# Attention ordered by query half: all groups for the first 256 queries, then all for the last

## The chip, the cores and the metric

The program runs on the 8 cores of one Trainium2 chip, each with its own data and no exchange between them. The metric is the device time of one execution in microseconds (us), taken on the slowest core. Five engines work side by side on a core: PE (TensorE, matrix products; PEld is its weight load), DVE (VectorE), ACT (ScalarE), POOL (GpSimd) and SP (SyncE, which here only issues DMAs). They meet through semaphores: an instruction waits until a semaphore has reached a value.

## The reference

Three layers, of which the middle one is the attention that is changed:

```
x = x + 0.5 * ffn(layernorm(x))
x = x + attention(layernorm(x))
x = x + 0.5 * ffn(layernorm(x))

def attention(x):                         # x: 4 sequences of 1024 rows of 512
    Q = (x @ Wq.T + bq)  -> 32 heads of 16 ; K, V = ... -> 8 groups of 16
    Q, K = rope(Q, K)                     # 4 query heads share one K and V group
    w = softmax(Q @ K.T / 4)              # over 1024 keys
    return (w @ V) as rows of 512 @ Wo.T + bo
```

## The kernel before

Two cores share a sequence: each computes K and V for all 1024 rows and the attention of its own 512 queries (TQ). The first layer and the projections come before, the last feed-forward layer after; both stay as they are.

**One group.** The attention goes over the 8 groups, `for n in range(NG)`. For a group there are 16 *row maxima* (`maxima`, L1360): PE multiplies 128 queries of one head by all 1024 keys into one of two buffers `max_ps`, and DVE takes the maximum of each row (L1571). These maxima must then stand as two more rows under the queries `q`, so that the score product subtracts them. They get there by a chain: PE turns them (`turn_maxima`, L1381), ACT copies them out (L1525), POOL splits them into two float16 parts (L1503, L1505), and SP issues four DMAs into `q` (`store_max`, L1322). Only when these have landed may PE start the group's scores.

**Scores.** A group has 8 steps `kc` (128 keys each) of 4 *units*. A unit is one score product of 128 keys by 512 queries of one head (L1387) into one of three `score_ps` banks and one exponential of it on ACT (L1553). After each second unit PE multiplies four heads' probabilities by V (`weigh`, L1396) into `out_ps`. Between the units PE also issues the row maxima of later groups, two per step. `LEAD` says how far they are ahead: 22 maxima stand before the first score product, and the maxima of group n+1 are turned at unit 22 of group n's 32, ten units before its scores.

**Leaving the loop.** When a group is done, ACT copies `out_ps` at unit 5 of the next group (L1532), and two DMAs move the weighted sums to `heads_out` and the softmax sums to `sums` (`move_out`, L1330). Two groups make one of the four chunks c of 128 features. DVE inverts the sums (`invert`, L1579) and POOL multiplies (`scale`, L1490); the first two chunks' inversions stand between the maxima of groups 5 and 7. PE then multiplies by Wo (`project`, L1410; 4 chunks by 4 row blocks s of 128 make 16 products). They write into the banks of `max_ps`, so none can start before the last row maximum. Four of them (`BESIDE`) stand beside the last group's units, twelve after it. Then, block by block, DVE adds the rows and takes statistics (L1584), POOL takes a root (L269), DVE normalises (L1591), PE turns (L1472), ACT and DVE write the two float16 parts (L1560, L1597), and the last layer starts.

**The queues.** Every engine works through its list in the written order. SP's is: load the first queries and the keys; for each of the late projection jobs (`first`, `second`, `LAST_JOB`) store its queries to memory once POOL has made their low part (L406), wait for the store, load them back (L413); `store_max(0)` stands just ahead of LAST_JOB's store; then Wo (L1350), then for each group move_out and store_max. ACT writes LAST_JOB's high part (L375) at unit 8 of group 0.

## Time and profile before

| what | us |
| --- | --- |
| median of 3 runs (lowest, highest) | 594.01 (591.57, 594.10) |
| the profiled execution's own time | 594.23 |
| its span, on core 5, the slowest | 592.1 |
| spans of all eight cores | 578.2 to 592.1 |
| PE busy in it | 524.4 (89%) |
| DVE busy | 416.1 (70%) |
| ACT busy | 325.1 (55%) |
| POOL busy | 122.4 (21%) |

The profile is of the slowest core. The attention lies between about 272 and 501 us of it. A line of a timeline gives the start in us, the time it covers, the engine, the line of the code, what is written from what, how many instructions are merged (x4), and in brackets how long the engine was idle before and what ended that. PEclk is the clock that PE was granted, as a share of full speed.

### The profile page before, as it was taken

To read this page: it belongs to the slowest core of one execution; us is meant where nothing else is said; L and a number is where in the kernel's file an instruction comes from. 1 tells how busy PE (TensorE), PEld (TensorE's weight loads), DVE (VectorE), ACT (ScalarE), POOL (GpSimd) and SP (SyncE) were. 2 spreads that over 40 slices of the span, in tenths; PEclk is the share of its full clock that TensorE was granted. 3 is DMA by queue.
4 is the path that set the end of the run, shared out by engine and by line. 5 is a ranking of instruction groups with operands and counts; after the bars stand their busy time and mean duration, and the time that the engine had idled before them with its cause. 6 is when DMAs were issued, how large, how long until landed. Compare 5 with 4: busy or idle time off the path is not lost. (4 is left out here: it accounts for less than half of the span.)

```text
span 592.1 us, 8680 instructions; the slowest of 8 cores (578.2 to 592.1 us)
## 1 busy us (share of the span) xinstructions
PE 524.4 (89%) x3158; PEld 204.5 (35%) x3158; DVE 416.1 (70%) x690; ACT 325.1 (55%) x599; POOL 122.4 (21%) x121
## 2 busy tenths in 40 slices
PE   1487888988989999996989999999989995999997
PEld 0243333433434455572211222222222232444443
DVE  2999999999999755322488899999996027222223
ACT  4567757757765302111105899988979742333331
POOL 0502323323323321111225200010011012122222
PEclk9999999999999999998555899999999997899999
DMA  7422345222200100005440400000000000000001
GB/s 210 129 70 60 84 124 163 75 70 71 82 28 0 37 0 2 28 27 114 69 106 10 117 20 19 20 2 19 19 19 2 19 19 0 1 0 2 0 2 71
DMA packets 17898, 28.28 MB, mean 48 GB/s; under 512 B 2232, under 2 KB 6712, under 8 KB 17852
## 3 DMA queue, kind: packets, MB, share of 16 engines
q1 hardware_dynamic: 17856, 27.73, 16.6%
q8 instruction: 25, 0.41, 0.3%
q14 instruction: 17, 0.14, 0.1%
HBM read 22.15 MB, written 3.41 MB: 43 GB/s over the span
## 5 line engine op out<-in xcount | busy, mean ns | idle before, releaser
L1571 DVE TENSOR_REDUCE at_neg_max<-at_max_ps 128x1 f32<-128x1024 f32 x128 | 148.3, 1213 | 26.6 <-PE at_max_ps L1371 26.0
L1553 ACT ACTIVATE at_probs<-at_score_ps 128x512 f32<-128x512 f32 x256 | 138.9, 596 | 24.9 <-PE at_score_ps L1387 20.6
L1371 PE MATMUL at_max_ps<-scratch,at_q 48*128 48x512 f16 x256 | 89.2, 436 | 8.9 <-DVE at_neg_max L1571 6.0
L1387 PE MATMUL at_score_ps<-at_q,scratch 50*128 50x512 f16 x256 | 83.2, 397 | 1.2 <-DMA at_q<-at_max_parts 1.2
L1396 PE MATMUL at_out_ps<-at_probs,v 128*32 128x256 f32 x1024 | 82.1, 400 | 0.7 <-ACT at_probs L1553 0.4
L877 POOL TENSOR_TENSOR scratch<-scratch 128x512 f32<-128x512 f32 x30 | 48.3, 1611 | 128.4 <-ACT scratch L806 128.4
L933 PE MATMUL f_up_ps<-late,wt 128*128 128x512 f16 x256 | 60.4, 379 | 10.2 <-DVE scratch L621 10.2
L933 PE MATMUL f_gate_ps<-late,wt 128*128 128x512 f16 x256 | 62.0, 386 | 2.4 <-DVE late L610 1.5
L1110 DVE SCALAR_TENSOR_TENSOR f_h<-f_up_ps,hr_factor,f_gate 128x512 f32<-128x512 f32 x16 | 12.0, 751 | 47.2 <-PE f_up_ps L1161 47.2
L643 DVE SCALAR_TENSOR_TENSOR early<-early 128x512 bf16<-128x512 bf16 x48 | 43.2, 900 | 0.0
L1396 PEld LDWEIGHTS at_out_ps<-at_probs,v 128*32 128x32 f32 x1024 | 21.4, 109 | 52.0 <-issue 26.6
L907 PE MATMUL f_total_ps<-early,f_group 128*128 128x512 bf16 x48 | 19.9, 414 | 21.9 <-ACT early L779 17.0
L933 PEld LDWEIGHTS f_up_ps<-late,wt 128*128 128x128 bf16 x256 | 24.0, 97 | 43.6 <-issue 17.1
L1387 PEld LDWEIGHTS at_score_ps<-at_q,scratch 50*128 50x128 f16 x256 | 17.0, 94 | 57.4 <-ACT at_probs L1553 46.7
L933 PEld LDWEIGHTS f_gate_ps<-late,wt 128*128 128x128 bf16 x256 | 24.9, 99 | 33.9 <-issue 3.8
L802 ACT CAST f_h_hi<-scratch 128x512 f16<-128x512 f32 x16 | 9.9, 618 | 48.4 <-DVE scratch L621 48.4
L1579 DVE RECIPROCAL w_qkv<-w_qkv 128x128 f32<-128x128 f32 x16 | 14.3, 925 | 30.5 <-DMA w_qkv<-at_out 30.5
L770 ACT ACTIVATE early<-early 128x512 bf16<-128x512 f32 x48 | 29.9, 622 | 8.2 <-DMA early<-units 7.6
L1161 PE MATMUL f_gate_ps<-scratch,wt 128*128 128x512 f16 x128 | 31.9, 395 | 1.7 <-PEq L1227 1.7
L940 PE MATMUL f_out_ps<-wt,scratch 128*128 128x512 bf16 x128 | 31.7, 379 | 0.0
L1161 PE MATMUL f_up_ps<-scratch,wt 128*128 128x512 f16 x128 | 31.2, 388 | 0.0
L774 ACT ACTIVATE late<-early 128x512 bf16<-128x512 f32 x48 | 29.7, 619 | 0.0
(160 smaller groups left out, 760.5 us busy)
## 6 DMA issues: line engine op xcount, KB each, us to landing
early<-units SPq DMA_DIRECT2D x48, 256.0 KB, 2.6
rows<-x SPq DMA_DIRECT2D x2, 1024.0 KB, 11.4
w_qkv<-w_qkv_t SPq DMA_DIRECT2D x1, 1536.0 KB, 8.6
q_rows<-late SPq DMA_DIRECT2D x12, 128.0 KB
at_q<-q_rows SPq DMA_DIRECT2D x8, 192.0 KB, 3.4
scratch<-k_rows SPq DMA_DIRECT2D x2, 672.0 KB, 10.4
late<-w_o_t SPq DMA_DIRECT2D x1, 1024.0 KB, 6.8
late<-at_out SPq DMA_DIRECT2D x8, 128.0 KB, 2.7
```

The lines of the kernel that those rows point to most:

```text
L643: nc.vector.scalar_tensor_tensor(out=diff[:, u % 2, :], in0=scl[:, u % SCALES, :], scalar=LEAST, in1=mag[:, u % MAGS, :], op0=ALU.max, op1 ...
L770: nc.scalar.activation(mag[:, u % MAGS, :], raw[:, u % RAW, :], ACT.Abs).then_inc(mags, 1)
L774: nc.scalar.activation(sgn[:, u % SIGNS, :], raw[:, u % RAW, :], ACT.Sign).then_inc(sgns, 1)
L877: nc.gpsimd.tensor_tensor(sqsum[:, t, :], before, sq[:, r % SQ, :], ALU.add).then_inc(accs, 1)
L933: last = nc.tensor.matmul(ps[:], wt[:, gate_up_unit(c, n), d, :], part[:, t, d, :], start=(d == 0 and part is xt_hi), stop=(d == DC - 1 an ...
L940: last = nc.tensor.matmul((out0_ps, out1_ps)[t][s][:], part[t][:, place(t, c), s * P:(s + 1) * P], wt[:, project_unit(c)].rearrange("p c n ...
L1161: last = nc.tensor.matmul(ps[:], wt[:, gate_up_unit(c, n), d, :], part[:, d, :], start=(d == 0 and part is xt_hi), stop=(d == DC - 1 and p ...
L1371: done = nc.tensor.matmul(max_ps[m % 2][:, half * QB:(half + 1) * QB], q[held, n, j // SLOTS, c * P:(c + 1) * P], k[held, n, half * QB:(ha ...
L1387: nc.tensor.matmul(score_bank((n, unit))[:], k[held, n, kc * P:(kc + 1) * P], q[held, n, j // SLOTS, :], start=True, stop=True, tile_posit ...
L1396: last = nc.tensor.matmul(out_ps[2 * HD * j:2 * HD * (j + 1), cols], v[:, kc, n].rearrange("p d o -> p (d o)"), probs[:, kc % PBUF, j, col ...
L1553: nc.scalar.activation(probs[:, kc % PBUF, ORDER[i], :], score_bank((n, unit))[:], ACT.Exp, scale=HD ** -0.5).then_inc(exps, 1)
L1571: nc.vector.tensor_reduce(neg_max[:, n % 2, column:column + 1], max_ps[m % 2][:], AX.X, ALU.max, negate=True).then_inc(maxed, 1)
```

## The change

A step of the outer loop is now an *item* w, 16 of them: group `w % 8`, and query half `w // 8`. Items 0 to 7 are all groups for the first 256 queries, items 8 to 15 all groups for the last. An item has 8 row maxima and 16 units in 4 steps p. A unit is still one product of 512 columns, but these are 256 queries of two heads, and a step covers two blocks of 128 keys. Two items fill `out_ps` and are copied out together, by four DMAs of half the size. The turning of the maxima is now at unit 6 of 16, again ten units ahead, with 14 maxima before the first score product. One item's maxima are a 4 x 256 block (before, 16 x 128 for a group), turned in two pieces. Inversions and scalings all stand behind the last row maximum. Six projection products stand beside the last item; then come the other eight for which the sums are there, the turning of row blocks 0 and 1, the last two products, and blocks 2 and 3.

```diff
@@ -1196,24 +1196,45 @@
 RING = 3
 PBUF = 4
-SU = KC * GH
-MU = GH * TQ // P
+HALVES = 2
+ITEMS = NG * HALVES
 QB = TQ
-TURN_KC = 5
...
-MAXIMA = MU // KC
-LEAD = MU - TURN_KC * MAXIMA
...
-TURN_UNIT = TURN_KC * GH + 2
...
-ORDER = (0, 2, 1, 3)
-UNITS = [(2 * (u // 8) + 1 - u % 2, u // 2 % 4) for u in range(MU)]
-BESIDE = 4
+QH = TQ // HALVES
+STEPS = KC // 2
+SU = STEPS * 4
+MU = GH * QH // P
+CH = QH // P
+TURN_STEP = 1
+MAXIMA = MU // STEPS
+LEAD = MU - TURN_STEP * MAXIMA
+TURN_UNIT = TURN_STEP * 4 + 2
+UNITS = [(2 * (u // 4) + 1 - u % 2, u // 2 % CH) for u in range(MU)]
+def item_of(w):
+    return w % NG, w // NG
+def unit_of(p, i):
+    return 2 * p + i % 2, i // 2
+BESIDE = (DC - 1) * CH
 LAST_JOB = len(JOBS) - 1
 MAX_DMAS = 2 * SLOTS
-OUT_DMAS = 2
+OUT_DMAS = 4
...
+PRODUCTS = [(c, s) for half in range(HALVES) for c in range(DC) for s in range(half * CH, (half + 1) * CH)]
+def scaled_before(c, s):
+    return (s // CH * DC + c) * CH + s % CH
...
@@ -1254,7 +1275,7 @@
         made_ps = {j: score_ps[1 + j % 2] for j in range(EARLY_JOBS + 1, len(JOBS))}
         swapped_ps = out_ps
-        turn_ps = score_ps + [out_ps]
+        turn_ps = proj_ps[0:CH] + [score_ps[s][:] for s in range(SUB - CH)]
...
-                        sp.dma_start(q[row:row + 1, n], max_parts[slot * (MU // SLOTS):(slot + 1) * (MU // SLOTS), n % 2, r, :]
-                                     ).then_inc(max_in[n % 2], 16)
-            def move_out(n):
-                sp.wait_ge(out_copied, n + 1)
-                group = slice(n % 2 * (GH * HD), (n % 2 + 1) * (GH * HD))
-                for first, dst in enumerate((heads_out, sums)):
-                    sp.dma_start(dst[group, n // 2, :], out[first:P:2, n % 2, :]).then_inc(out_moved[n % 2], 16)
+                        sp.dma_start(q[row:row + 1, n, :, half * QH:(half + 1) * QH],
+                                     max_parts[slot * (GH // SLOTS):(slot + 1) * (GH // SLOTS), w % 2, r, :]
+                                     ).then_inc(max_in[w % 2], 16)
+            def move_out(pair):
+                half, c = divmod(pair, DC)
+                sp.wait_ge(out_copied, pair + 1)
+                for g in range(2):
+                    group = slice(g * (GH * HD), (g + 1) * (GH * HD))
+                    for first, dst in enumerate((heads_out, sums)):
+                        sp.dma_start(dst[group, c, half * QH:(half + 1) * QH], out[first:P:2, pair % 2, g * QH:(g + 1) * QH]
+                                     ).then_inc(out_moved[pair % 2], 16)
...
-            for n in range(NG):
-                if n > 0:
-                    move_out(n - 1)
-                if n + 1 < NG:
-                    store_max(n + 1)
-            move_out(NG - 1)
+            for w in range(ITEMS):
+                if w > 0 and w % 2 == 0:
+                    move_out(w // 2 - 1)
+                if w + 1 < ITEMS:
+                    store_max(w + 1)
+            move_out(PAIRS - 1)
...
-            def turn_maxima(n):
-                pe.wait_ge(maxed, n * MU + MU)
-                wait_bank(pe, ("max", n))
-                nc.tensor.transpose(score_bank(("max", n))[0:MU, 0:P], neg_max[:, n % 2, :], ident).then_inc(m_turned, 1)
-            def scores(n, kc, i):
-                unit, j = kc * GH + i, ORDER[i]
...
+            def scores(w, p, i):
+                (n, half), (kc, slot) = item_of(w), unit_of(p, i)
+                use = (w, p * 4 + i)
+                wait_bank(pe, use)
+                held = rows_of(slot, WITH_MAX)
+                nc.tensor.matmul(score_bank(use)[:].rearrange("k (h t) -> k h t", t=QH), k[held, n, kc * P:(kc + 1) * P],
+                                 q[held, n, :, half * QH:(half + 1) * QH], start=True, stop=True,
                                  tile_position=(held.start, 0)).then_inc(s_done, 1)
...
             def project(step):
-                c, s = divmod(step, SUB)
-                pe.wait_ge(scaled, c * SUB + s + 1)
-                if s == 0:
-                    if c == 0:
-                        pe.wait_ge(w_o_in, 16)
-                        pe.wait_ge(maxed, NG * MU)
+                c, s = PRODUCTS[step]
+                pe.wait_ge(scaled, scaled_before(c, s) + 1)
+                if step == 0:
...
+                    for i in range(4):
...
+                        step = (w - (ITEMS - 1)) * 2 * STEPS + p * 2 + i // 2
+                        if i % 2 == 0 and 0 <= step < BESIDE:
+                            project(step)
                         if i % 2 == 0:
                             continue
-                        if kc == 0 and n > 0:
-                            weigh(n - 1, KC - 1, i // 2)
-                        elif kc == 1 and i == 3:
-                            after(pe, out_copied, n)
-                            weigh(n, 0, 0)
-                            weigh(n, 0, 1)
-                        elif kc >= 2:
...
+                        if p == 0 and w > 0:
+                            weigh(w - 1, STEPS - 1, i // 2)
+                        elif p == 1 and w % 2 == 0:
+                            if i == 3:
+                                after(pe, out_copied, w // 2)
...
+                        elif p > 0:
+                            weigh(w, p - 1, i // 2)
             for part in range(2):
-                weigh(NG - 1, KC - 1, part)
-            for step in range(BESIDE, DC * SUB):
-                project(step)
-            for s in range(SUB):
+                weigh(ITEMS - 1, STEPS - 1, part)
+            def turn(s):
                 pe.wait_ge(normed, s + 1)
                 for c in range(DC):
                     last = nc.tensor.transpose(turn_ps[s][:, subtile(c)], xn[:, s, subtile(c)], ident)
                 last.then_inc(turned, 1)
+            for step in range(BESIDE, DC * SUB - CH):
+                project(step)
+            for s in range(CH):
+                turn(s)
+            for step in range(DC * SUB - CH, DC * SUB):
+                project(step)
...
-            for n in range(NG):
-                h = n % 2
-                if n >= 5 and n % 2 == 1:
-                    for s in range(SUB):
-                        scale((n - 5) // 2, s)
-                if n == 1:
+            for w in range(ITEMS):
+                h = w % 2
+                pool.wait_ge(m_copied, w + 1)
+                nc.gpsimd.tensor_copy(max_parts[:, h, 0, :], max_rows[:, h, :]).then_inc(m_high, 1)
+                pool.wait_ge(m_high, w + 1)
+                nc.gpsimd.tensor_tensor(max_parts[:, h, 1, :], max_rows[:, h, :], max_parts[:, h, 0, :],
+                                        ALU.subtract).then_inc(m_split, 1)
+                if w == 1:
                     pool.wait_ge(bias_o_in, 16)
                     for s in range(SUB):
                         nc.gpsimd.tensor_tensor(rows[:, s, :], rows[:, s, :], bias_o[:], ALU.add).then_inc(biased, 1)
-                pool.wait_ge(m_copied, n + 1)
...
-                if n == 0:
+                if w == 0:
...
-            for c in (DC - 2, DC - 1):
-                for s in range(SUB):
-                    scale(c, s)
-            for s in range(SUB):
+            for c, s in PRODUCTS[:-CH]:
+                scale(c, s)
+            for s in range(CH):
+                projections.root(pool, NSUB + s)
+            for s in range(CH, SUB):
+                scale(DC - 1, s)
+            for s in range(CH, SUB):
                 projections.root(pool, NSUB + s)
...
-            for n in range(NG):
+            for w in range(ITEMS):
                 for unit in range(SU):
-                    kc, i = divmod(unit, GH)
+                    p, i = divmod(unit, 4)
                     if i == 0:
-                        after(act, pv_done, n * KC + kc + 1 - PBUF)
-                    if unit == GH + 1 and n > 0:
-                        copy_output(n - 1)
-                    if unit == 2 * GH and n == 0:
+                        after(act, pv_done, w * STEPS + p + 1 - PBUF)
+                    if unit == 5 and w % 2 == 0 and w > 0:
+                        copy_output(w // 2 - 1)
+                    if unit == 8 and w == 0:
                         projections.high(act, LAST_JOB)
-                    act.wait_ge(s_done, n * SU + unit + 1)
-                    nc.scalar.activation(probs[:, kc % PBUF, ORDER[i], :], score_bank((n, unit))[:], ACT.Exp,
+                    act.wait_ge(s_done, w * SU + unit + 1)
...
-                    if unit == TURN_UNIT and n + 1 < NG:
-                        copy_maxima(n + 1)
-            copy_output(NG - 1)
+                    if unit == TURN_UNIT and w + 1 < ITEMS:
+                        copy_maxima(w + 1)
...
-            for m in range(NG * MU):
-                n, u = m // MU, m % MU
-                if u % 2 == 0 and u // 2 < SUB and n >= 5 and n % 2 == 1:
-                    invert((n - 5) // 2, u // 2)
+            for m in range(ITEMS * MU):
                 maxima(m)
-            for s in range(SUB):
-                invert(DC - 2, s)
+            for c, s in PRODUCTS[:-CH]:
+                invert(c, s)
             dve.wait_ge(biased, SUB)
-            for s in range(SUB):
+            for s in range(CH):
+                add_rows(s)
+            for s in range(CH):
+                normalise(s)
+            for s in range(CH):
+                low_part(s)
+            for s in range(CH, SUB):
                 invert(DC - 1, s)
-            add_rows(0)
-            for s in range(1, SUB):
+            for s in range(CH, SUB):
                 add_rows(s)
-                normalise(s - 1)
-                if s >= 2:
-                    low_part(s - 2)
-            normalise(SUB - 1)
-            for s in range(SUB - 2, SUB):
+            for s in range(CH, SUB):
+                normalise(s)
+            for s in range(CH, SUB):
                 low_part(s)
```

PE at the place where the first scores start and the second maxima are turned (square is the identity matrix, `at_max_ps` the row-maxima products, `at_score_ps` scores or turned maxima). First the kernel before, then the changed one:

```order
L1381 MATMUL at_score_ps<-square,at_neg_max 16x128
L1371 MATMUL at_max_ps<-scratch,at_q 128x512 x10
L1387 MATMUL at_score_ps<-at_q,scratch 128x512
L1371 MATMUL at_max_ps<-scratch,at_q 128x512
L1387 MATMUL at_score_ps<-at_q,scratch 128x512
```

```order
L1410 MATMUL at_score_ps<-square,at_neg_max 4x128 x2
L1399 MATMUL at_max_ps<-scratch,at_q 128x512 x10
L1418 MATMUL at_score_ps<-at_q,scratch 128x512
L1399 MATMUL at_max_ps<-scratch,at_q 128x512
L1418 MATMUL at_score_ps<-at_q,scratch 128x512
```

The same five row maxima (ten products) stand between the first turning and the first score; a turning is now two instructions, and there are 16 of them instead of 8.

SP from the second late job on (`at_q<-q_rows` loads queries, `q_rows<-late` stores LAST_JOB's, `late<-w_o_t` is Wo, the copy buffer `at_out` is now a part of `late`). Before, then changed:

```order
L413 DMA at_q<-q_rows 48x4x512 x2
L1322 DMA at_q<-at_max_parts 1x8x128 x4
L406 DMA q_rows<-late 8x16x512 x3
L413 DMA at_q<-q_rows 48x4x512 x2
L1350 DMA late<-w_o_t 128x4x512
L1322 DMA at_q<-at_max_parts 1x8x128 x4
L1330 DMA late<-at_out 64x512
L1330 DMA w_qkv<-at_out 64x512
L1322 DMA at_q<-at_max_parts 1x8x128 x4
```

```order
L413 DMA at_q<-q_rows 48x4x512 x2
L1344 DMA at_q<-at_max_parts 1x2x256 x4
L406 DMA q_rows<-late 8x16x512 x3
L413 DMA at_q<-q_rows 48x4x512 x2
L1376 DMA late<-w_o_t 128x4x512
L1344 DMA at_q<-at_max_parts 1x2x256 x8
L1355 DMA late<-late 64x256
L1355 DMA w_qkv<-late 64x256
L1355 DMA late<-late 64x256
L1355 DMA w_qkv<-late 64x256
L1344 DMA at_q<-at_max_parts 1x2x256 x8
```

The order is the same, but the second `store_max`, which used to serve unit 32, now serves unit 16, and still stands behind LAST_JOB's store and load and Wo.

DVE behind the last row maximum, in the changed kernel (`w_qkv` holds the softmax sums):

```order
L1614 TENSOR_REDUCE at_neg_max<-at_max_ps 128x1 x128
L1621 RECIPROCAL w_qkv<-w_qkv 128x128 x14
L1626 TENSOR_TENSOR rows<-rows,at_max_ps 128x512
L260 BN_STATS small<-rows 128x6
L262 BN_AGGR small<-small 128x2
L264 TENSOR_SCALAR small<-small 128x1
L1626 TENSOR_TENSOR rows<-rows,at_max_ps 128x512
L260 BN_STATS small<-rows 128x6
L262 BN_AGGR small<-small 128x2
L264 TENSOR_SCALAR small<-small 128x1
L1633 TENSOR_SCALAR scratch<-rows,small 128x512 x2
L1639 TENSOR_TENSOR scratch<-at_max_ps,scratch 128x4x128 x2
```

Eight inversions that stood between the row maxima have moved behind them; the two inversions of the last item's sums stand behind all of the rows above, the low parts of blocks 0 and 1 (L1639) among them.

## Rows read from the trace of the kernel before

**Rows 1.** Cores: span, and mean granted clock of PE.

```profile
core 0: 579.4 us, clock 0.962
core 5: 592.1 us, clock 0.948
```

**Rows 2.** Timeline of DVE in mid-attention.

```profile
348.58 12.87 DVE L1571 TENSOR_REDUCE at_neg_max<-at_max_ps 128x1 f32<-128x1024 f32 x11
```

**Rows 3.** Timeline of PE, first scores and a group's turn.

```profile
298.65 1.04 PE L1371 MATMUL at_max_ps<-scratch,at_q 48*128 48x512 f16 x4
...
316.24 0.63 PE L1387 MATMUL at_score_ps<-at_q,scratch 50*128 50x512 f16 x1
...
339.67 0.39 PE L1387 MATMUL at_score_ps<-at_q,scratch 50*128 50x512 f16 x1 [0.20 <-DMA at_q<-at_max_parts]
...
352.25 0.28 PE L1381 MATMUL at_score_ps<-square,at_neg_max 128*16 128x128 f32 x1
352.46 0.39 PE L1387 MATMUL at_score_ps<-at_q,scratch 50*128 50x512 f16 x1
...
358.42 0.39 PE L1387 MATMUL at_score_ps<-at_q,scratch 50*128 50x512 f16 x1 [0.25 <-DMA at_q<-at_max_parts]
```

**Rows 4.** Timeline of SP's queue.

```profile
305.55 0.80 SPq L413 DMA_DIRECT2D at_q<-q_rows  x2
311.94 2.72 SPq L1322 DMA_DIRECT2D at_q<-at_max_parts  x4
323.23 1.91 SPq L406 DMA_DIRECT2D q_rows<-late  x3
...
328.54 0.44 SPq L1350 DMA_DIRECT2D late<-w_o_t  x1
...
354.49 2.76 SPq L1322 DMA_DIRECT2D at_q<-at_max_parts  x4
...
391.97 2.75 SPq L1322 DMA_DIRECT2D at_q<-at_max_parts  x4
...
413.37 2.75 SPq L1322 DMA_DIRECT2D at_q<-at_max_parts  x4
```

**Rows 5.** Timeline of ACT.

```profile
321.36 0.62 ACT L375 CAST late<-late 128x512 f16<-128x512 f32 x1
...
353.37 0.25 ACT L1525 ACTIVATE at_max_rows<-at_score_ps 16x128 f32<-16x128 f32 x1
...
362.08 9.38 ACT L1553 ACTIVATE at_probs<-at_score_ps 128x512 f32<-128x512 f32 x17
```

**Rows 6.** Instructions of a tile: ns of one, least/median/most.

```profile
L1503 POOL CAST at_max_parts<-at_max_rows x8: 279/280/281, 311.1 to 452.7; 16x128 f16<-16x128 f32 x8
L1505 POOL TENSOR_TENSOR at_max_parts<-at_max_rows,at_max_parts x8: 415/416/416, 311.5 to 453.1; 16x128 f16<-16x128 f32 x8
```

**Rows 7.** POOL's groups by width: busy us, mean ns; idle before.

```profile
L1490 POOL TENSOR_TENSOR late<-late,w_qkv 128x128 f32<-128x128 f32 x16 | 7.1, 452 | 44.6 <-DVE w_qkv L1579 44.6
L355 POOL TENSOR_TENSOR late<-late,tables 128x512 f32<-128x512 f32 x5 | 6.3, 1262 | 12.6 <-ACT late L340 7.2 <-POOLq L468 5.4
```

**Rows 8.** SP's issues by line: ns of one, least/median/most.

```profile
L1322 SPq DMA_DIRECT2D at_q<-at_max_parts x32: 624/642/691, 311.9 to 455.6; - x32
L1336 SPq DMA_DIRECT2D scratch<-anchor x4: 272/347/423, 271.9 to 276.5; - x4
```

**Rows 9.** Timeline behind the last scores.

```profile
480.71 10.57 PE L1410 MATMUL at_max_ps<-late 128*128 128x512 f32 x24
484.83 3.39 DVE L1579 RECIPROCAL w_qkv<-w_qkv 128x128 f32<-128x128 f32 x4 [30.47 <-DMA w_qkv<-at_out]
...
500.59 0.69 DVE L1597 TENSOR_TENSOR scratch<-at_out_ps,scratch 128x512 f16<-128x512 f32 x1 [0.36 <-ACT scratch L1560]
```

**Rows 10.** PE by stretch: busy of each engine, PEclk, DMA.

```profile
316.20:337.00 20.80, 20.80 (x154) 4.65 (x152) 16.98 (x16) 15.17 (x30) 6.75 (x7) 0.68 0.31 89
```

140 lines of the change are left out of this document (74 added, 66 removed).

## The prediction

> **What bounds the kernel now.** I read the spans of the cores first, then the timelines of DVE and PE in the attention, then SP's queue, ACT and POOL around one turning of maxima, and the stretch behind the last scores.
>
> Core 5 sets the time with 592.1 us, while core 0 needs 579.4 [rows 1]. Its lower mean clock is the difference, and the 12.7 us arise ahead of the attention's steady part, so core 5 is the one to follow.
>
> In the steady part DVE is the bound. Its row maxima stand without a gap, 11 of them in 12.87 us, 1.17 each [rows 2]; from one store_max to the second after it two groups pass in 391.97 - 354.49 = 37.48 us [rows 4], which is 32 times 1.171. A step with two maxima thus takes 2.34 us. The reader is to see one more thing here: PE has no reserve against the chain of the maxima. It turns them at 352.25 and starts the next group's scores at 358.42, and waits 0.20 and 0.25 us for the DMA ahead of 339.67 and 358.42 [rows 3]. From group start to turning are 12.58 us, the chain takes 6.17, together 18.75: as long as DVE's 16 maxima, 18.74. The chain just fits.
>
> After the last maximum ACT is the bound: 17 exponentials take 9.38 us [rows 5], 0.55 each, 2.21 a step.
>
> **The change, part by part.** S0, S1 are the starts of the first scores of items 0 and 1.
>
> *The start.* Only 8 maxima must be ready before the first turning. The eighth stands in the four products at 298.65 [rows 3], so it is turned at about 301 and split at about 303. But SP's list keeps store_max(0) behind the load of the second job, issued at 305.55 and over at 306.35 [rows 4]. From the first issue of a store_max to the scores it is 358.42 - 354.49 = 3.93 us [rows 3, 4]. So S0 = 306.4 + 3.9 = 310.3, against 316.24 [rows 3]: 5.9 us earlier.
>
> *Item 1.* It now needs its maxima at unit 16, and SP issues them behind LAST_JOB's store, load and Wo. These hang on ACT's high part at unit 8 (321.36, [rows 5]), then POOL's low part, the store at 323.23, its landing, and Wo at 328.54, over at 328.98 [rows 4]. From the first scores to SP free are 12.74 us, and no instruction of it changes. So SP is free at 323.0, and S1 = 327.0. Between S0 and S1 lie 16.7 us. PE needs 11 to 15 for item 0 (the first eight steps took 339.67 - 316.24 = 23.4 [rows 3], the low clock [rows 10] in the earlier ones), so it waits 2 to 5 us and the DMA chain sets S1. In the kernel before the same unit 16 comes four steps ahead of 339.67, at 330.1. Of the 5.9 us, 3.1 are left.
>
> *The inversions.* Eight of them stood between the maxima and cost DVE 413.37 - 391.97 - 18.74 = 2.66 us twice [rows 4] (once inside that interval, once for the next chunk). They now stand behind the last maximum, where DVE has nothing to do: -5.3. POOL's scalings move with them and are hidden there too.
>
> *Maxima beside more steps.* With 14 instead of 22 ahead, 57 steps instead of 53 carry maxima, at 2.34 instead of 2.21: +0.5. *Two more products beside the last item.* One takes 10.57 / 12 = 0.88 us [rows 9]. The cost is between 0 (hidden under ACT) and 1.8; PE has little room in a step, so I take 1.5.
>
> *The chain of the maxima.* This decides. There are 16 items, and an item lasts only 8 x 1.171 = 9.37 us for DVE. The two maxima that a turning needs are reduced by about 3.2 us after the start of an item (0.65 for their products, two reductions, 0.2 to PE, as in [rows 3]). The old chain of 6.17 on top gives 9.37: again a fit with nothing to spare, but now every stage of the chain is longer and is passed twice as often.
> - PE: a second turning, 352.46 - 352.25 = 0.21 us [rows 3].
> - ACT: 4 x 256 instead of 16 x 128. The copy of 128 columns takes 0.25, an exponential of 512 takes 0.55 [rows 5]; 128 more columns are 0.10.
> - POOL: widths of 128 and 512 take 452 and 1262 ns [rows 7], so 128 more columns add 0.27 to the subtraction. 16 partitions take about what 128 do (415 against 452 [rows 6, 7]), so fewer partitions give nothing back. For the cast (280 ns) no wider row exists: between 0 and 0.27, I take 0.13.
> - SP: four issues of 642 ns [rows 8], with a new shape. The nearest rows are the same line at 642 and the two-row anchors at 347. I take 642, because source and target stay in the same memory and the engine's work is the same line; the other end is the first rival.
>
> The sum is 0.71 us. It is not hidden: PE stands at the wait in order, and behind it stand this item's maxima products, for which DVE would then wait. Items 1 to 14 feed the starts of 2 to 15: 14 x 0.71 = +9.9. In the seven even items among them ACT also copies `out_ps` (about 0.5 us) at unit 5, just ahead of unit 6 and of the copy of the maxima. There ACT has about 0.3 us of room, so +0.16 each, +1.1. SP's four move_out issues (about 2.3 us) fit into the time until the split, so they add nothing; without that room they would add up to 0.5 us each.
>
> *Behind the last scores.* Before, from 480.71 to the end of the last low part at 501.28 [rows 9] are 20.6 us. Now: eight products 7.0, the two turnings until 8.3, ACT's copy and the two low parts until 9.8. Only then come the last two inversions (their DMAs landed at about 5), until 11.5, scaling and two products until 13.0, rows and statistics until 15.8, root, normalising, turning, copy and low part until 19.8. Half of what the new order could bring is lost because the low parts stand ahead of the inversions: -0.8.
>
> **Sum.** -3.1 - 5.3 + 0.5 + 1.5 + 9.9 + 1.1 - 0.8 = +3.8 us on the profiled execution's 594.2, which is 598.0. The median of the runs lies 0.2 below that execution: 597.8.
>
> **Rivals.**
>
> *Cheaper issues.* The row that moves is now 2 pieces of 256 instead of 8 of 128, and the anchors, also two rows, take 347 ns [rows 8]. Four issues would be 1.2 us shorter, more than the 0.71. Then DVE is the bound, but not at 9.37: after each turning PE has only one maximum queued, and the doubled weigh in even items makes DVE wait about 0.5, in odd ones 0.15. That is 14 x 0.33 = 4.6 in place of 11.0, and S1 comes 2.4 earlier: 3.8 - 11.0 + 4.6 - 2.4 = -5.0, 589. Against it: all 32 issues of this line lie in 624 to 691 ns. Half the saving would give about 590, so this is close to a switch. The Trainium skill ("DMA: Bandwidth & Descriptors", section "Why a DMA increments its semaphore by 16 and not by 1") says that such a transfer is spread over the largest number of engines up to 16 that divides the slowest dimension of both sides; by it the new form goes over 2 engines instead of 8. If the issue time follows that number, the time is this rival's 589; if not, it is the sum's 597.8. No row of this trace separates the two.
>
> *The chain is hidden altogether*, because landing and cast are short and PE gets ahead: without the 11.0 it is -7.2, 587. Against it speak the two waits of 0.20 and 0.25 [rows 3], which show no reserve.
>
> *The clock falls again, which makes it slower still.* Between 316.2 and 337.0 PE had 0.68 of its clock [rows 10], and eight steps took 339.67 - 316.24 = 23.4 us [rows 3] instead of 18.7, 4.7 more. PE's new wait ahead of S1 is 2 to 5 us of standing still. If the clock drops to 1.2 GHz there and stays for as long, 4.7 us come on top: 602.5. For it: this stretch stood at the low level already. Against it: the waits of 0.2 us change nothing. The Trainium skill ("TensorE: Matmul & The Clock Gate", "HAM oscillation — how this bites in real kernels") says that waits on DMAs between bursts of products bring the clock down again. By that rule this rival's 602.5 would be the time; the trace of before has no such wait in mid-attention to test it.
>
> **How the numbers follow.** The sum 0.45, cheaper issues 0.30, hidden chain 0.10, clock 0.15. About 0.5% (3 us, 591 to 597) is what a measurement of this kernel can tell from no change. The sum's own range is 594 to 601, from the cast's bounds (0 to 0.27, fourteen times, -1.8 and +2.0) and the two products. A quarter of it is within 0.5%, and so is a tenth of the cheaper issues, with some of the rest. That gives faster 0.36, same 0.18, slower 0.46. The range goes from 587.5 to 603.
>
> **What would show it.** After: S0 5 to 6 us earlier; ahead of item 1 a PE wait of 2 to 5 us, released by the DMA; store_max to store_max about 10.1 to 10.3 us instead of 9.4, with PE waiting about 0.7 us for `at_q<-at_max_parts` at each item start and DVE idle with it; the subtraction about 0.68 us; the last inversions behind the low parts. I am wrong if the issues of store_max take 0.35 to 0.5 us, if the items follow each other at 9.4 us, or if PE's clock is low in items 1 and 2.

## The result, and the profile after

The changed kernel takes 600.33 us (median of 4 runs, 596.76 to 600.99) against 593.36 for the kernel before (591.57 to 594.10): a ratio of 1.0125, 95% interval 1.0092 to 1.0157. That is 7.4 us slower by the ratio. The forecast was +3.8. The profiled execution took 600.27 us, 6.0 more than the one before.

First the spans of its cores (span, mean granted clock of PE):

```profile
core 0: 590.0 us, clock 0.959
core 4: 589.7 us, clock 0.956
core 6: 597.4 us, clock 0.946
core 7: 598.4 us, clock 0.948
```

In the kernel before, six of the eight cores needed 578 to 579, the slowest 592.1 [rows 1]. So a typical core has lost 12 us, and the slowest one, which alone counts, 6. The slowest cores are again those that reach the attention late (cores 6 and 7 have their first scores 6 to 8 us behind the others), and the change costs them least, as the next rows show. From here core 7 of after is held against core 5 of before.

SP's queue and PE in the first two items of the changed kernel (start, time covered, idle before and what ended it):

```profile
305.37 2.47 SPq L1344 DMA_DIRECT2D at_q<-at_max_parts  x4
...
321.71 0.80 SPq L413 DMA_DIRECT2D at_q<-q_rows  x2
322.55 0.44 SPq L1376 DMA_DIRECT2D late<-w_o_t  x1
323.04 16.93 SPq L1344 DMA_DIRECT2D at_q<-at_max_parts  x8
```

```profile
309.40 0.58 PE L1418 MATMUL at_score_ps<-at_q,scratch 50*128 50x512 f16 x1 [3.19 <-DMA at_q<-at_max_parts]
312.89 0.59 PE L1410 MATMUL at_score_ps<-square,at_neg_max 128*4 128x128 f32 x2
328.82 0.61 PE L1418 MATMUL at_score_ps<-at_q,scratch 50*128 50x512 f16 x1 [7.38 <-DMA at_q<-at_max_parts]
334.76 0.43 PE L1410 MATMUL at_score_ps<-square,at_neg_max 128*4 128x128 f32 x2
...
341.06 0.39 PE L1418 MATMUL at_score_ps<-at_q,scratch 50*128 50x512 f16 x1
```

The first scores start 6.8 us earlier than at 316.24 [rows 3]. PE then finishes item 0 and stands still for 7.38 us, because the maxima of item 1 are issued only at 323.0. Item 1 starts at 328.82, which is 1.3 earlier than unit 16 before (330.1 in the prediction). And the wait costs clock. These are stretches of core 7 (busy time and count of each engine; behind them the granted clock, DMA share and GB/s):

```profile
322.00:328.00 6.00, 0.00 (x0) 0.00 (x0) 0.22 (x1) 0.00 (x0) 1.10 (x1) 0.72 0.87 222
328.00:334.00 6.00, 5.18 (x32) 1.00 (x36) 2.50 (x3) 2.69 (x6) 0.00 (x0) 0.50 0.06 22
334.00:340.00 6.00, 5.85 (x62) 1.31 (x54) 5.28 (x5) 4.88 (x11) 1.05 (x2) 0.93 0.01 2
```

PE had come to 0.85 between 316 and 322. While it does nothing, the clock falls to the lower of the two levels (0.50, 1.2 GHz), and the first half of item 1, until about 334.8, runs there: the item takes 12.24 us (328.82 to 341.06) where the steady ones take 9.9. Core 0 runs the same course 7.5 us earlier (PE, then the clock of two stretches):

```profile
321.28 0.61 PE L1418 MATMUL at_score_ps<-at_q,scratch 50*128 50x512 f16 x1 [7.74 <-DMA at_q<-at_max_parts]
```

```profile
310.00:316.00 6.00, 3.54 (x40) 0.81 (x36) 4.33 (x4) 3.80 (x8) 5.60 (x6) 1.00 0.36 109
316.00:322.00 6.00, 0.72 (x4) 0.13 (x4) 0.00 (x0) 0.02 (x1) 0.00 (x0) 0.51 0.67 193
```

It had reached 1.00 and falls just as far, to 0.51 and 0.50 from 316 to 328. The wait is as long as core 7's; what differs is the kernel before. There core 0 was at 1.00 from 316 on, core 5 only from about 330; units 0 to 15 took 12.6 us on core 0 and 14.0 on core 5, units 16 to 31 8.3 and 9.5. After, both cores need 19.3 to 19.4 us up to item 1, and 12.9 and 12.2 for it. Core 0 also gained only 4.1 us at the first scores (306.07 to 301.97) where core 7 gained 6.8. So at the start of item 2 core 0 is 7.2 us behind the kernel before (334.16 against 326.99), and core 7 only 1.4. The Trainium skill's section on HAM oscillation ("TensorE: Matmul & The Clock Gate") says that waits on DMAs between bursts of products bring the clock down; this trace agrees (1.00 to 0.51 in a wait of 7.74 us).

In the steady part DVE no longer works without gaps. DVE, then PE and ACT, around an even item's turning:

```profile
366.18 1.23 DVE L1614 TENSOR_REDUCE at_neg_max<-at_max_ps 128x1 f32<-128x1024 f32 x1 [0.60 <-PE at_max_ps L1399]
367.72 17.51 DVE L1614 TENSOR_REDUCE at_neg_max<-at_max_ps 128x1 f32<-128x1024 f32 x15 [0.31 <-PE at_max_ps L1399]
```

```profile
364.48 0.38 PE L1410 MATMUL at_score_ps<-square,at_neg_max 128*4 128x128 f32 x2 [0.26 <-DVE at_neg_max L1614]
364.79 0.39 PE L1418 MATMUL at_score_ps<-at_q,scratch 50*128 50x512 f16 x1
364.80 0.39 PE L1399 MATMUL at_max_ps<-scratch,at_q 48*128 48x512 f16 x1
365.72 0.39 PE L1418 MATMUL at_score_ps<-at_q,scratch 50*128 50x512 f16 x1 [0.54 <-ACT at_probs L1596]
365.73 0.39 PE L1399 MATMUL at_max_ps<-scratch,at_q 48*128 48x512 f16 x1
366.04 1.07 PE L1430 MATMUL at_out_ps<-at_probs,v 128*32 128x256 f32 x16
```

```profile
364.59 0.58 ACT L1574 COPY late<-at_out_ps 128x512 f32<-128x512 f32 x1
365.05 1.10 ACT L1596 ACTIVATE at_probs<-at_score_ps 128x512 f32<-128x512 f32 x2
```

PE has waited for DVE before the turning, so no maximum is queued behind it. ACT copies `out_ps` at that moment, its exponentials come late, unit 7 waits 0.54 us for a score bank, and the maximum's product waits behind it: 0.60 on DVE. Then the doubled `weigh` (16 products, 1.07) gives the 0.31. Sixteen maxima (18.74) and 0.91 make the 19.65 us that a pair of items takes. The first pair takes 20.34. There SP's last issue of move_out took 1.53 us (346.68) instead of 0.58, store_max behind it came late, and item 3 waits:

```profile
351.82 0.39 PE L1418 MATMUL at_score_ps<-at_q,scratch 50*128 50x512 f16 x1 [0.62 <-DMA at_q<-at_max_parts]
```

The wait of 0.7 us for the maxima's DMAs that I forecast at each item is not there. PE, SP and PE's weight load at an odd item's turning and the next start:

```profile
374.79 0.38 PE L1410 MATMUL at_score_ps<-square,at_neg_max 128*4 128x128 f32 x2
...
377.60 2.36 SPq L1344 DMA_DIRECT2D at_q<-at_max_parts  x4
...
381.04 0.09 PEld L1418 LDWEIGHTS at_score_ps<-at_q,scratch 50*128 50x128 f16 x1 [0.60 <-DMA at_q<-at_max_parts]
```

From the turning to the next item it is 6.26 us, where the chain had 6.17 before. The weight load waits 0.60 us for the DMA where it otherwise idles 0.41, about the 0.2 us of before, and DVE does not stop. Each stage is longer as forecast (cast 386 ns, subtraction 660, PE and ACT about 0.1 each), and the first issue comes 2.81 us behind the turning instead of 2.24. But from the first issue to the scores it is 3.45 instead of 3.93; the four issues take 2.36 us instead of 2.76.

The last item and what follows on PE:

```profile
471.55 0.39 PE L1418 MATMUL at_score_ps<-at_q,scratch 50*128 50x512 f16 x1
471.86 1.12 PE L1443 MATMUL at_max_ps<-late 128*128 128x512 f32 x2
472.92 0.39 PE L1418 MATMUL at_score_ps<-at_q,scratch 50*128 50x512 f16 x1
473.24 0.64 PE L1430 MATMUL at_out_ps<-at_probs,v 128*32 128x256 f32 x8
473.81 0.39 PE L1418 MATMUL at_score_ps<-at_q,scratch 50*128 50x512 f16 x1
...
488.78 7.13 PE L1443 MATMUL at_max_ps<-late 128*128 128x512 f32 x16
```

With a product of Wo (an `L1443` line above), two units take 473.81 - 471.55 = 2.26 us; without one 1.11. A product beside costs 1.15, behind the scores 7.13 / 8 = 0.89. Before, the first three also stood 2.26 apart; the prediction's 0.88 was the price of the ones behind.

The last products start at 488.78, 8.1 us later than before (480.71, [rows 9]). From there to the end of the last low part (508.41) are 19.6 us, 1.0 less than before.

### The profile page after: what moved, and what is told of

Same layout as the page of the kernel before. It is cut to its first block and busy times, and to the rows that moved or that the text cites. A ratio compares the mean times of both kernels' runs of the same rounds, so it can differ in the third digit from the quotient of the medians.

```text
span 598.4 us, 8829 instructions; the slowest of 8 cores (589.7 to 598.4 us)
## 1 busy us (share of the span) xinstructions
PE 517.3 (86%) x3182; PEld 202.7 (34%) x3182; DVE 418.3 (70%) x690; ACT 327.0 (55%) x607; POOL 133.3 (22%) x137
## 5 line engine op out<-in xcount | busy, mean ns | idle before, releaser
L1614 DVE TENSOR_REDUCE at_neg_max<-at_max_ps 128x1 f32<-128x1024 f32 x128 | 149.9, 1220 | 43.9 <-PE at_max_ps L1399 42.7
L1399 PE MATMUL at_max_ps<-scratch,at_q 48*128 48x512 f16 x256 | 86.0, 422 | 3.2 <-DMA at_q<-q_rows 2.1
L1430 PE MATMUL at_out_ps<-at_probs,v 128*32 128x256 f32 x1024 | 83.5, 406 | 0.4 <-ACT at_probs L1596 0.4
L1538 POOL CAST at_max_parts<-at_max_rows 4x256 f16<-4x256 f32 x16 | 6.2, 386 | 128.2 <-ACT at_max_rows L1567 128.2
```

Of the source, the lines that this page charges most:

```text
L1399: done = nc.tensor.matmul(max_ps[m % 2][:, half * QB:(half + 1) * QB], q[held, n, j // SLOTS, first:first + P], k[held, n, half * QB:(half ...
L1430: last = nc.tensor.matmul(out_ps[2 * HD * j:2 * HD * (j + 1), cols], v[:, kc, n].rearrange("p d o -> p (d o)"), probs[:, p % PBUF, part, j ...
L1614: nc.vector.tensor_reduce(neg_max[:, w % 2, c, column:column + 1], max_ps[m % 2][:], AX.X, ALU.max, negate=True).then_inc(maxed, 1)
```

## The experiments

"Changed" below is the changed kernel. Its profiled core 7 is the measure for traces, its ratio 1.0125 for times. Every ratio is to the kernel before, with its 95% interval in brackets; a gain "by the ratio" is the difference of two such ratios, and it carries 2 to 3 us of uncertainty. The first four runs weigh where the time went; the others undo one thing each; the last ones put things together.

**Wo's load behind the second store_max**

```diff
-            sp.dma_start(w_o, w_o_t...).then_inc(w_o_in, 16)
             for w in range(ITEMS): ...
                     store_max(w + 1)
+                if w == 0:
+                    sp.dma_start(w_o, w_o_t...).then_inc(w_o_in, 16)
```

> The changed kernel, with Wo's load moved behind the second store_max in SP's list. In the changed kernel SP issues Wo's 1 MB at 322.55 and store_max(1) at 323.04, and the scores of item 1 start at 328.82, 5.8 us later, where other store_max take about 3.6. Theory 1 (the four small transfers are held up by Wo's megabyte in the DMA engines): the issue moves 0.5 us forward, the landing takes 3.6 us again, item 1 starts at about 326.1, so 2.7 us are gained, and a little more if the clock falls less. Theory 2 (the landing is slow for another reason, for instance because PE starts cold): only the 0.5 us of the issue. Against the kernel before: 1.0080 by theory 1, 1.0115 by theory 2.

Measured 597.22 us, ratio 1.0091 (1.0069 to 1.0113). Its core 4, which starts late as core 7 does, has the first scores at 310.03:

```profile
326.83 0.60 PE L1419 MATMUL at_score_ps<-at_q,scratch 50*128 50x512 f16 x1 [4.20 <-DMA at_q<-at_max_parts]
```

Item 1 starts 2.0 us earlier, and that is all of the gain by the ratio (2.0 us; the intervals overlap, so the trace carries this one). From first issue to scores it is now 326.83 - 322.94 = 3.9 us, as the prediction had it; behind Wo's load it was 328.82 - 323.04 = 5.8. The four small DMAs shared the engines with 1 MB in flight. The PE wait of 4.2 that is left lies in the forecast range of 2 to 5.

**Both first store_max ahead of the last job's store**

```diff
                     store_max(0)
+                    store_max(1)
                 heads.store(sp, j)
...
-                if w + 1 < ITEMS:
+                if 0 < w and w + 1 < ITEMS:
                     store_max(w + 1)
```

POOL makes that job's low part behind the second split for it, and later items store as before.

> The changed kernel, with the second store_max directly behind the first in SP's list, and on POOL the split of item 1's maxima ahead of LAST_JOB's low part. The wait of 7.4 us ahead of item 1 then has no cause: the maxima of item 1 are copied out at 314.6 and can be split and stored by about 319.7, before PE is done with item 0 at about 321. Theory 1 (this wait also brought the clock down for item 1, which took 12.2 us instead of 9.9): item 1 starts near 321.5, 7.3 us earlier, and itself takes 2.3 less, together 9.6 us less than the changed kernel, about 590.5, ratio to before 0.995. Theory 2 (the clock falls at that place anyway, wait or no wait): only the 7.3 us or less, ratio about 1.000. LAST_JOB's queries come some 3 us later, but are needed only for the maxima of item 6, which PE issues in item 4.

Measured 591.01 us, ratio 0.9998 (0.9963 to 1.0033): 7.5 us back. That is the figure of theory 2, and theory 1's 0.995 is outside. Core 7 (first scores 309.65) issues the first move_out at 336.50 instead of 344.85 and has this clock:

```profile
322.00:328.00 6.00, 5.84 (x64) 1.54 (x62) 5.82 (x6) 5.50 (x12) 1.44 (x3) 1.00 0.35 86
328.00:334.00 6.00, 4.56 (x50) 1.11 (x48) 4.68 (x5) 4.33 (x9) 0.00 (x0) 1.00 0.53 181
```

PE's 7.38 us ahead of item 1 are gone, and with them the second fall of the clock. So the mechanism is theory 1's, though the time is not: the first move_out comes 8.35 us earlier, and a part of the gain is lost again in a wait of 1.44 us ahead of item 2, at 332.71. Its store_max is issued at 327.93 and takes 4.8 us to the scores, behind Wo's load issued at 324.83. This is the largest single cause: the place of one store_max in SP's list is worth as much as the whole net loss.

**ACT's copy of one column** (the attention's result is left out)

```diff
-                nc.scalar.copy(out[:, n % 2, :], out_ps[:]).then_inc(out_copied, 1)
+                nc.scalar.copy(out[:, n % 2, 0:1], out_ps[:, 0:1]).then_inc(out_copied, 1)
```

> The changed kernel, but ACT copies only one column of the 512 of out_ps when a pair of items is done; the other 511 columns of the attention's result are left out, the semaphores and the DMAs stay. Two theories of what makes an item last 9.9 us instead of 9.37. Theory A, the one on record in the prediction: the chain of the maxima (turning, copy, split, four DMAs) is longer than the item allows, and ACT's copy of out_ps costs only 0.16 in the even items: 1.1 us gained over all. Theory B, formed from the trace of the changed kernel: DVE starves only in even items, 0.60 us behind the turning because ACT's copy of out_ps delays the exponential of unit 5, whose bank unit 7 and its row maximum need, and 0.31 at the doubled weigh. Then the 0.60 shrinks to about 0.3 as in odd items or nothing, and a pair of items takes 19.0 to 19.3 instead of 19.65: 2.5 to 4.2 us gained, plus 0.4 a pair for ACT where it is the bound.

Measured 597.65 us, ratio 1.0082 (1.0054 to 1.0110). DVE at an even turning:

```profile
386.50 1.22 DVE L1614 TENSOR_REDUCE at_neg_max<-at_max_ps 128x1 f32<-128x1024 f32 x1 [0.18 <-PE at_max_ps L1399]
```

The 0.60 has become 0.18, and a pair takes 19.22 instead of 19.65. The last two move_out, too, are 23.83 apart instead of 24.25. That is 0.43 seven times, 3.0 us (2.6 by the ratio), inside theory B's range (2.5 to 4.2) and three times theory A's 1.1.

**The cast of the maxima twice**

```diff
-                nc.gpsimd.tensor_copy(max_parts[:, h, 0, :], ...).then_inc(m_high, 1)
+                for again in range(2):
+                    nc.gpsimd.tensor_copy(max_parts[:, h, 0, :], ...).then_inc(m_high, 1)
...
```

> The changed kernel, but POOL makes the cast of every item's maxima twice, which lengthens the chain of the maxima by 0.39 + 0.08 = 0.47 us and touches nothing else on the way. Theory A (the chain sets the item's length): each of items 1 to 14 gets 0.47 longer, +6.6 us, ratio to before about 1.024. Theory B (DVE's starving in even items sets it, the chain has room): the starts of the odd items, which PE reaches about 0.7 us after their maxima have landed, do not move; the starts of the even items have hardly any room and may give up to 0.47 each, so between 0 and 3.3 us, ratio 1.0125 to 1.018.

Measured 604.10 us, ratio 1.0220 (1.0182 to 1.0259). By time alone this is nearer to theory A. In the trace of core 3 the wait of PE for the DMAs, seen until now only in the first pair, comes in every pair:

```profile
381.66 0.39 PE L1418 MATMUL at_score_ps<-at_q,scratch 50*128 50x512 f16 x1 [0.57 <-DMA at_q<-at_max_parts]
```

A pair takes 20.25, 0.60 more for the 0.94 that two chains grew. About 0.45 of it falls on the even items' starts, where DVE now stands idle for that long, and 0.15 on the odd ones'. So theory B was right on where the room is, and its range (up to 3.3 us) was a little short: six pairs are 3.6 us. Of the 5.6 us by the ratio the trace thus accounts for 3.6. The chain had no room at the even starts and about 0.3 us at the odd ones. It does not set the pace of the changed kernel, but it stands right behind what does.

**Turning at unit 2**

```diff
-TURN_STEP = 1
+TURN_STEP = 0
```

> The maxima of the next item are turned at unit 2 instead of 6, and 16 maxima instead of 14 stand ahead of the first score; the chain of maxima has 14 units instead of 10. Theory A (the chain paces the items): its 6.3 us then fit with over 1 us to spare, an item takes 9.4, a pair 18.75 instead of 19.65, so 6 to 7 us less than the changed kernel, ratio to before about 1.001 to 1.002. Theory B (DVE runs dry behind the even turning, because ACT's copy and the doubled weigh hold PE's maxima back): the copy at unit 5 and the doubled weigh at unit 7 are still there, DVE still waits 0.3 to 0.6 in even items, a pair takes 19.1 to 19.4, 2 to 3.5 us less, ratio about 1.007 to 1.009. If the earlier turning instead holds PE back for a maximum that is not yet reduced, a pair stays at 19.65 or more.

Measured 601.72 us, ratio 1.0151 (1.0110 to 1.0192): neither theory. A pair takes 19.73, as in the expectation's last case, but for another reason. SP and PE of core 3:

```profile
387.28 0.53 SPq L1355 DMA_DIRECT2D late<-late  x1
...
389.09 0.58 SPq L1355 DMA_DIRECT2D w_qkv<-late  x1
389.71 9.84 SPq L1344 DMA_DIRECT2D at_q<-at_max_parts  x8
```

```profile
384.06 0.38 PE L1410 MATMUL at_score_ps<-square,at_neg_max 128*4 128x128 f32 x2
...
393.28 0.39 PE L1418 MATMUL at_score_ps<-at_q,scratch 50*128 50x512 f16 x1 [0.48 <-DMA at_q<-at_max_parts]
```

The maxima are turned four units earlier, but their store_max stands behind move_out in SP's list, which waits for ACT's copy at unit 5 and then takes four issues. It leaves at 389.71, 5.65 us after the turning. Neither theory had SP's queue in it.

**The same with store_max ahead of move_out**

```diff
             for w in range(ITEMS):
+                if w + 1 < ITEMS:
+                    store_max(w + 1)
                 if w > 0 and w % 2 == 0:
                     move_out(w // 2 - 1)
-                if w + 1 < ITEMS:
-                    store_max(w + 1)
```

> As the run with the turning at unit 2, and SP issues each even item's store_max ahead of move_out instead of behind it. Theory D: with the turning at unit 2 the maxima's DMAs stood behind ACT's copy at unit 5 and four issues of move_out, so PE waited 0.48 us for them at the odd starts and the earlier turning gained nothing. Then that wait goes, DVE idles only 0.26 a pair behind the doubled weigh, a pair takes 19.0 to 19.1 instead of 19.73, 4 to 5 us less than that run, ratio 1.007 to 1.009. Theory A2 (the queue is nothing, PE cannot place its products earlier): a pair stays at 19.7, ratio 1.015.

Measured 595.90 us, ratio 1.0037 (1.0010 to 1.0064), better than theory D's 1.007 to 1.009. SP and DVE of core 6:

```profile
364.71 2.36 SPq L1344 DMA_DIRECT2D at_q<-at_max_parts  x4
367.12 0.53 SPq L1355 DMA_DIRECT2D late<-late  x1
...
386.01 5.75 DVE L1614 TENSOR_REDUCE at_neg_max<-at_max_ps 128x1 f32<-128x1024 f32 x5 [0.26 <-PE at_max_ps L1399]
392.12 12.85 DVE L1614 TENSOR_REDUCE at_neg_max<-at_max_ps 128x1 f32<-128x1024 f32 x11 [0.37 <-PE at_max_ps L1399]
```

A pair takes 19.17, 0.56 less. What I had not counted is the first pair, 19.18 instead of 21.04. From the first move_out to the seventh that makes 4.5 us (119.7 to 115.2). With the copy three units away from the turning, a pair stands 0.43 above DVE's 18.74 instead of 0.91, 0.26 of it in one wait.

**No products beside the last item**

```diff
-BESIDE = (DC - 1) * CH
+BESIDE = 0
```

> All products by Wo stand behind the last scores, none beside the last item. From the trace of the changed kernel a product beside makes two units take 2.26 us instead of 1.11, 1.15 more, while one behind the scores takes 0.87. Theory C (PE has no room beside the scores): the last item becomes 6.9 shorter, the stretch behind it 5.2 longer, 1.7 us less in all, ratio about 1.0095. Rival: the products beside are what brings the first half's rows to DVE early, and what is late then is late for the end too: 0 to 1 us more, ratio 1.0125 to 1.014.

Measured 599.58 us, ratio 1.0094 (1.0061 to 1.0127). The time between the last two move_out falls from 24.25 to 17.30, 6.95 for six products (1.16 each), and the six more behind (0.88 each) give 5.3 back; 1.8 us less by the ratio, as theory C has it. The intervals overlap, so the traces carry this one.

**The last two inversions ahead of the low parts**

```diff
-            for s in range(CH):
-                low_part(s)
             for s in range(CH, SUB):
                 invert(DC - 1, s)
+            for s in range(CH):
+                low_part(s)
```

> The last two inversions stand ahead of the low parts of row blocks 0 and 1. In the changed kernel DVE waits 1.99 us for ACT ahead of those low parts, and the two inversions take 1.75: they fit into that wait. If the second half's inversion, product, rows and statistics are the chain that sets the end (the prediction's step), it starts 3 us earlier and the end comes 1.5 to 2 us earlier, ratio about 1.0095. Rival: the last layer already starts on the first half's rows and ACT or PE sets the end, then 0 to 0.3, ratio 1.0125.

Measured 599.48 us, ratio 1.0089 (1.0058 to 1.0120), 2.1 less. These intervals overlap too, and again the trace decides. DVE of core 5:

```profile
495.75 1.76 DVE L1621 RECIPROCAL w_qkv<-w_qkv 128x128 f32<-128x128 f32 x2
497.83 1.29 DVE L1639 TENSOR_TENSOR scratch<-at_max_ps,scratch 128x512 f16<-128x512 f32 x2 [0.32 <-ACT scratch L1603]
```

They stand in what was a wait of 1.99. From the first added rows to the last low part's end it is 506.54 - 490.84 = 15.7 us; in the changed kernel it was 508.41 - 490.02 = 18.4. The second half's chain did set the end.

**The kernel before, with only its eight inversions (and scalings) moved behind the last maximum**

> The kernel before with only its eight inversions and scalings moved behind the last row maximum (none of the rest of the change). By the prediction's term they cost DVE 2.66 us twice in the steady part, and behind the last maximum they are hidden beside the last group: 5.3 us less, ratio 0.991. Rival: the first product by Wo, beside the last group, then waits for its inversion and scaling, which gives 1 to 2 us back: ratio 0.993 to 0.995.

Measured 587.55 us, ratio 0.9905 (0.9870 to 0.9941): 5.6 us for 5.3 forecast. In the trace the four intervals between move_out that held them take 77.3 us instead of 82.6: 5.3. This is the best part of the change, and it needs nothing of the rest.

**The same without products beside the last group** (`BESIDE = 0`)

> The kernel before with its eight inversions behind the last maximum and no products beside the last group. Theory C (a product costs 1.15 beside and 0.87 behind): four products give 1.1 us, ratio 0.9885 after 0.9905 with the inversions alone. Rival: 0, ratio 0.9905.

Measured 587.86 us, ratio 0.9892 (0.9848 to 0.9935). The 1.1 us of theory C are smaller than the intervals, but the traces decide it, against theory C. Without the four products the last two intervals between move_out take 35.15 us instead of 38.91, so four cost 3.76, not 4.6: the fourth stands beside ACT's copy of `out_ps` and costs little. The sixteen behind take 14.00 instead of 10.57. That leaves 0.3 us.

**Three edits together** (both store_max first, inversions ahead of the low parts, no products beside)

> The changed kernel with three of the edits together: both first store_max ahead of LAST_JOB's store, no products beside, last inversions ahead of the low parts. If their gains add (7.5, 1.8 and 2.1 us by their ratios), 11.4 us less than the changed kernel, 589, ratio 0.993. If two of them share their gain (the last two are both in the stretch behind the scores), 590 to 591, ratio 0.995 to 0.997.

Measured 586.22 us, ratio 0.9883 (0.9843 to 0.9922). The single gains (7.5, 2.1 and 1.8) add up to 11.4; together they gave 14.4, with about 3 us of uncertainty on either side. They do not share a gain; whether the 3 us more are real is open. The profiled execution of this run, 597.64 us, was its slowest by 10 us, so no trace is read for the gain.

**Five edits together** (those, turning at unit 2, store_max ahead of move_out)

> The three edits, the turning at unit 2 and the swapped queue together. By theory D seven pairs of 19.05 instead of 19.65 give 4 us more, less 1.5 for the two maxima more ahead of the first scores: 586 to 587, ratio 0.988 to 0.990. By theory A2 the turning at unit 2 costs 2 us instead: 591, ratio 0.997.

Measured 580.52 us (580.26 to 581.10), ratio 0.9781 (0.9753 to 0.9809): 13 us faster than the kernel before, and the best version. Its spans are 569.4 to 578.7. DVE of its slowest core, 4:

```profile
319.43 17.81 DVE L1615 TENSOR_REDUCE at_neg_max<-at_max_ps 128x1 f32<-128x1024 f32 x15 [0.20 <-PE at_max_ps L1400]
337.50 18.92 DVE L1615 TENSOR_REDUCE at_neg_max<-at_max_ps 128x1 f32<-128x1024 f32 x16 [0.26 <-PE at_max_ps L1400]
```

DVE is the bound again from 319 on, and a pair takes 19.17. PE waits for the maxima's DMA only ahead of the first scores (0.61 us).

## Why the prediction was right on the side and not on the size

The side and the range hold: slower, 600.33 in 587.5 to 603. The size is 3.8 against 7.4 by the ratio. The largest step was wrong in its mechanism, and the side came out right in part by luck, as the end of this section shows. Step by step, on the profiled executions:

- *S0*: -5.9 forecast, -6.8 measured. Right; SP came to store_max at 305.37 instead of 306.4, and from there to the scores it was 4.0 us for a forecast 3.9.
- *S1*: -3.1 forecast, -1.3 measured. The step that missed is "SP free at 323.0, and S1 = 327.0": SP was free at 323.0, but the landing took 5.8 instead of 3.9, because Wo's load, which I had seen in the queue, was still on the DMA engines. The run with Wo moved put item 1 at 326.8.
- *Item 1*: I gave "the clock falls again" 0.15 and kept it out of the sum. It happened. Item 1 took 12.24 us instead of the 9.57 from 330.1 to 339.67 before, 2.7 more, of which 0.7 was forecast. Its price was 4.7; what it took was some 2.
- *The inversions*: -5.3 forecast, -5.6 measured alone by the ratio, -5.3 in the trace.
- *The chain of maxima and ACT's copy*: +9.9 and +1.1 forecast. This step failed. Its terms for cast, subtraction, PE and ACT were right within 0.1 us, but from the first issue to the scores, which it held equal at 3.93, it was 0.48 shorter. The chain as a whole grew by 0.09, not 0.71, so it did not hold PE and DVE back as forecast. What took its place is what the rival "cheaper issues" describes: DVE is the bound, with a wait at each turning of an even item. That rival had 0.33 an item; measured are 0.91 a pair, 0.46 an item. The six pairs up to the last move_out but one take 6.4 us more than DVE's 18.74 each, of which 0.7 is the wait behind move_out in the first pair, a cost that the prediction had put at nothing. The rival's price ignored ACT's copy, which the run with one column puts at 0.43 of the 0.91. So the largest term was too big by about 4 us and stood for the wrong mechanism, while four others (S1, item 1, the products, the dip below) were too small or missing.
- *Products beside*: +1.5 forecast for two more. Measured are 3.2: the six of after cost 6.95, the four of before 3.76 (by the two pairs of runs with and without them), since before's fourth stood beside ACT's copy and cost little. I had taken 0.88 as the upper price of one; that is the price behind the scores, and the trace of before had the other: the first and second product beside its last group start at 457.74 and 460.00, 2.26 apart.
- *The stretch behind*: 19.8 forecast, 19.6 measured, and "half of it is lost because the low parts stand ahead of the inversions" was right: the run that swaps them gets 2.1 us back.
- *A clock dip in item 14*, in no step. On core 7 alone, behind the last maximum:

```profile
459.90:471.50 11.60, 10.77 (x86) 2.67 (x86) 11.60 (x14) 8.97 (x19) 5.20 (x12) 0.85 0.07 23
```

It costs 1.6 us: from the move_out in this item to the first added rows core 7 takes 26.3, core 0 24.7.

From item 2 to the last products the sum of the measured terms is -5.3 (inversions) + 6.4 (six pairs) + 3.2 (products beside) + 1.6 (the dip) + 0.8 (the last two items, 17.30 against 16.48 us between the last two move_out in the runs without products beside; the 0.5 forecast for maxima beside more steps is in it) = 6.7, and the traces show 147.7 - 141.0 = 6.7. Another 0.8 us was gained behind the low parts, in the last layer; its cause was not looked for.

How much luck was in the side? Had only the chain's step come out as measured (6.7 instead of 11.0) and everything else as forecast, the sum would have been 3.8 - 4.3 = -0.5: no change. The sum came out on the slow side because S1 (1.8), the clock in item 1 (2.0), the products (1.7) and the dip (1.6) made up for it. The clock had been named as a rival; the others had not.

"Cheaper issues" did not happen at its size: one issue takes 559 ns at the median instead of 642, so four shrank by 0.3 to 0.4 us, not 1.2. The Trainium skill's rule on the spread of a transfer ("DMA: Bandwidth & Descriptors", section "Why a DMA increments its semaphore by 16 and not by 1") would have had the full saving if the issue time followed the number of engines; from eight to two it fell by an eighth. It does not follow that number here.

## What to carry to other kernels

When a loop's grain is halved, the same message is due twice as early: look in every queue for what stands ahead of it (here one store, one load and 1 MB of weights), since that cost more than all the longer stages of the chain. A step that waits for another engine's latest result should not coincide with a third engine's extra work: turning and copy three units apart, with the queue in the same order, were worth 5.2 us by the ratio, twice what it gave to shrink the copy to one column (2.6). And judge such a change by each core: the late core, which sets the time, lost 6 us, the others 12.

## What the runs showed of the hardware that I had not expected

- Behind four small transfers (1 KB each) the scores start 3.45 to 3.9 us after the first issue on free DMA engines, and 5.8 behind a 1 MB load whose issue ended 0.05 us before theirs began.
- PE's clock falls on a single wait in mid-attention: core 0 went from 1.00 to 0.50 over 7.7 us of standing still, and worked at 0.50 for about 8 us more (to 329.7); core 7 did so for about 6.
- A late dip, behind the last row maximum, came on exactly one core in each of six executions that turn at unit 6 and copy in full (core 7 here, 1.6 us; core 3 with the doubled cast, where the clock was 0.50 from 468 to 480 and the last stretch 6 us longer). In a seventh, the slowest execution of the three edits together, it came on three cores, and on core 5 the clock was 0.50 from 458 to 482 and the stretch 11.6 us longer. It came on none of the 24 cores (three kernels) that turn at unit 2, on none of the eight with the copy of one column, and on none of the 24 of the old form. Which wait starts it was not tested.
